# Summing the mask taps inside the convolution that makes r0

## The diff under test

The stage `mt_` is gone. The convolution `d0_` takes the tap weights and a new tensor of taps, and makes the taps from its own output tile while that lies in SBUF. Unit k's tile is multiplied two units later, between the two halves of `mids`: eight matmuls of 64 rows by 32 columns, 512 elements each, into the first bank pair of `ends`, which is free between the join of unit k+1 and the `ends` product of unit k+2 that goes there; that product is moved behind the other one and waits until ACT has copied the taps out. ACT makes two copies of 128x512 a unit; the SP queue issues eight stores of 24 partitions by 4 rows of 130 for unit k-5 behind the store of unit k-3, and the last two units' taps after the loop. The tensor of taps is now stored by image with 24 planes (18 used), its border rows are zeroed with those of other tensors in an earlier stage, and `mk_` loads it with 36 transfers on two queues where there were 18 on one.

```diff
+        tap_w = sb("tap_w", [P, 32]) if taps is not None else None
+        tap = [sb(f"tap{k}", [P, 2, 4, W + 2]) for k in range(2)] if taps is not None else None
...
+            def store_taps(k):
+                p, r0 = units[k]
+                sp.wait_ge(taps_copied, 2 * (k + 1))
+                for f in range(2):
+                    for m in range(2):
+                        for h in range(2):
+                            at, r = 32 * (2 * m + h), 1 + r0 + f * RB + 4 * h
+                            sp.dma_start(taps[1][2 * p + m, :, r:r + 4, :], tap[k % 2][at:at + TAPS_OUT, f])\
+                              .then_inc(taps_stored[k % 2], 16)
...
             for k in range(NU + 3):
...
                 if there(k - 3):
                     store(k - 3)
+                if taps is not None and there(k - 5):
+                    store_taps(k - 5)
+            if taps is not None:
+                for k in range(NU - 2, NU):
+                    store_taps(k)
+                for e in range(2):
+                    sp.wait_ge(taps_stored[e], 128 * (NU // 2))
...
+            def sum_taps(k):
+                pe.wait_ge(done, k + 1)
+                for m in range(2):
+                    for h in range(2):
+                        for f in range(2):
+                            at = 32 * (2 * m + h)
+                            acc = ends[at:at + 32, f, 0, :].rearrange("c (r w) -> c r w", w=W)
+                            mm = nc.tensor.matmul(acc, tap_w[half(f), :], out[k % 2][half(f), m, 4 * h:4 * h + 4, pad:pad + W],
+                                                  start=True, stop=True)
+                mm.then_inc(taps_summed, 1)
...
-                products(k, mids, (1, 2)).then_inc(mids_summed, 1)
+                if taps is not None and k >= 2:
+                    products(k, mids, (1, None))
+                    pe.wait_ge(joined, 2 * k)
+                    sum_taps(k - 2)
+                    products(k, mids, (None, 2)).then_inc(mids_summed, 1)
+                else:
+                    products(k, mids, (1, 2)).then_inc(mids_summed, 1)
...
-                products(k, ends, (0, 3)).then_inc(ends_summed, 1)
+                if taps is not None:
+                    products(k, ends, (None, 3))
+                    reach(pe, taps_copied, 2 * (k - 1))
+                    products(k, ends, (0, None)).then_inc(ends_summed, 1)
+                else:
+                    products(k, ends, (0, 3)).then_inc(ends_summed, 1)
+            if taps is not None:
+                for k in range(NU - 2, NU):
+                    pe.wait_ge(joined, 2 * NU)
+                    reach(pe, taps_copied, 2 * k)
+                    sum_taps(k)
...
+            def copy_taps(k):
+                act.wait_ge(taps_summed, k + 1)
+                reach(act, taps_stored[k % 2], 128 * (k // 2))
+                act.wait_ge(taps_zeroed, 2)
+                for f in range(2):
+                    act.activation(tap[k % 2][:, f, :, 1:W + 1], ends[:, f, 0, :].rearrange("c (r w) -> c r w", w=W), ACT.Copy)                       .then_inc(taps_copied, 1)
+
             for k in range(NU + 1):
+                if taps is not None and there(k - 2) and there(k):
+                    copy_taps(k - 2)
                 if there(k):
                     copy(k)
...
+            if taps is not None:
+                for k in range(NU - 2, NU):
+                    copy_taps(k)
...
                 dve.wait_ge(ends_summed, k + 1)
                 dve.wait_ge(mixed, 2 * (k + 1))
                 reach(dve, stored[k % 2], 64 * (k // 2))
+                if taps is not None:
+                    reach(dve, taps_summed, k - 1)
...
-def mask_taps(nc, name, src, weights, taps):
...
+        def load_taps(queue, p):
+            for k, (dh, dw) in enumerate(TAPS):
+                for m in range(2):
+                    both = t[k][:, p].rearrange("h (g m) w -> h g m w", m=2)[:, :, m, :]
+                    queue.dma_start(both, taps[2 * p + m, 2 * k:2 * k + 2, dh:dh + H, dw:dw + W].rearrange("g h w -> h g w"))\
+                         .then_inc(loaded, 16)
...
-            for k, (dh, dw) in enumerate(TAPS):
-                for p in range(PAIRS):
-                    sp.dma_start(t[k][:, p], taps[p, 4 * k:4 * k + 4, dh:dh + H, dw:dw + W].rearrange("m h w -> h m w"))\
-                      .then_inc(loaded, 16)
+            load_taps(sp, 0)
...
+            load_taps(act, 1)
...
-        conv3x3(nc, "d0_", [dec[3]], a.d0_w, r0, 1, S0, ACT.Identity, 1.0, raw("d0_b"), add=a.x)
-
-        mask_taps(nc, "mt_", r0, a.mask_w, taps)
+        conv3x3(nc, "d0_", [dec[3]], a.d0_w, r0, 1, S0, ACT.Identity, 1.0, raw("d0_b"), add=a.x, taps=(a.mask_w, taps))
```

More of the change, by code:

```diff
@@ L17 @@
 BANK = 512
+TAPS_OUT = 24
 TAPS = [(dh, dw) for dh in range(3) for dw in range(3)]
@@ L170, in _, with conv3x3 @@
             then(dve.tensor_tensor(n.gauss[:, 4:6], tmp[:, 4:6], tmp[:, 0:2], ALU.mult))
-def conv3x3(nc, name, srcs, weights, dst, pad, size, func, scale, bias, mul=None, add=None, relu_after=False, grown_from=None):
+def conv3x3(nc, name, srcs, weights, dst, pad, size, func, scale, bias, mul=None, add=None, relu_after=False, grown_from=None, taps=None):
     H = W = size
@@ L215, in conv3x3 @@
                                       *[f"{nm}_{k}" for nm in ("extra_loaded", "stored", "low_loaded") for k in range(2)],
-                                      "edges_made", "low_quarter_made", "columns_made", "wide_quarter_made", "slab_grown", "widths_zeroed"))
+                                      "edges_made", "low_quarter_made", "columns_made", "wide_quarter_made", "slab_grown", "widths_zeroed", "tap_w_loaded", "taps_summed", "taps_copied", "taps_stored_0", "taps_stored_1", "taps_zeroed"))
         (block, w_loaded, w_step, zeroed, v_made, last_v, mids_summed, ends_summed, copied, mixed, joined, scaled, multiplied, added,
@@ L220, in conv3x3 @@
         low_loaded = v[19 + SLABS:21 + SLABS]
-        edged, quartered, widened, wide_quartered, grown, widths_zeroed = v[21 + SLABS:]
+        edged, quartered, widened, wide_quartered, grown, widths_zeroed, tap_w_loaded, taps_summed, taps_copied = v[21 + SLABS:30 + SLABS]
+        taps_stored, taps_zeroed = v[30 + SLABS:32 + SLABS], v[32 + SLABS]
         done = relued if relu_after else added if add is not None else multiplied if mul is not None else scaled
@@ L284, in _ @@
             sp.dma_start(raw[:].rearrange("c s a b o -> c (s a b) o"), weights).then_inc(w_loaded, 16)
+            if taps is not None:
+                sp.dma_start(tap_w[:], taps[0]).then_inc(tap_w_loaded, 16)
             for k in range(NU + 3):
@@ L312, in products @@
                 for q, j in enumerate(js):
+                    if j is None:
+                        continue
                     for s in range(ns):
@@ L320, in products @@
                 return mm
+            def sum_taps(k):
[8 more added lines that the diff above has]
+                mm.then_inc(taps_summed, 1)
             pe.wait_ge(w_step, 4)
+            if taps is not None:
+                pe.wait_ge(tap_w_loaded, 16)
             for k in range(NU):
@@ L458, in _ @@
                    .then_inc(w_step, 1)
+            if taps is not None:
+                for k in range(2):
+                    dve.memset(tap[k][:], 0.0).then_inc(taps_zeroed, 1)
             if pad:
@@ L1841, in _ @@
             dve.memset(kept[:], 0.0).then_inc(step, 1)
-            dve.wait_ge(loaded, START + 16 * (1 + 9 * PAIRS))
+            dve.wait_ge(loaded, START + 16 * (1 + 9 * IMG))
             for k in range(1, 9):
@@ L2220, in network @@
     r0 = dram("r0", [PAIRS, P, S0 + 2, S0 + 2])
-    taps = dram("taps", [PAIRS, 36, S0 + 2, S0 + 2])
+    taps = dram("taps", [IMG, TAPS_OUT, S0 + 2, S0 + 2])
     gates = dram("gates", [PAIRS, 4, S0 + 2, S0 + 2])
@@ L2228, in network @@
     n.padded = [(hx[0], 3)]
-    n.padded_later = ([(t, 3) for t in hx[1:]] + [(t, 1) for t in skip + [dec[3], r0, r1a]] + [(gates, 1)])
+    n.padded_later = ([(t, 3) for t in hx[1:]] + [(t, 1) for t in skip + [dec[3], r0, r1a]] + [(gates, 1), (taps, 1)])
     flat = lambda t: t.rearrange("p c h w -> p c (h w)")
@@ L2395 @@
     arrays["mask_b"] = np.broadcast_to(np.stack([M("mask1_b")[0], M("mask2_b")[0]]), (P, 2))
-    mask_w = np.zeros((P, 36), np.float32)
+    mask_w = np.zeros((P, 32), np.float32)
     for t, (dh, dw) in enumerate(TAPS):
         for k in range(2):
-            for m in range(2):
-                mask_w[m * C:(m + 1) * C, 4 * t + 2 * k + m] = M(f"mask{k + 1}_w")[0, :, dh, dw]
+            mask_w[:, 2 * t + k] = both(M(f"mask{k + 1}_w")[0, :, dh, dw])
     arrays["mask_w"] = mask_w
```

## The program it belongs to

```python
residual = _conv(d, p['d0_w'], p['d0_b'], 1)
r0 = x + residual
# layer 1: a mask is a 3x3 convolution of r0 from 64 channels to one, twice (two weights)
mask_k = _conv(r0, mask_k_w, 1) + mask_k_b      # k = 1, 2
# sigmoid, kept where it is at least THRESH, smoothed with a 3x3 Gaussian: it multiplies conv_k's output
```

## The kernel as it stood

| what | value |
|---|---|
| time, median of 3 runs (lowest to highest) | 7110.15 us (7098.16 to 7116.1) |
| time of the profiled execution | 7107.61 us |
| its span | 7105.8 us |
| PE busy over the span | 5198.2 us (73%) |
| DVE busy over the span | 5158.4 us (73%) |
| ACT busy over the span | 4308.1 us (61%) |
| POOL busy over the span | 4059.8 us (57%) |
| moved by DMA | 773.57 MB, mean 109 GB/s |
| first matmul of `mids` in two units of `d0_` that follow each other | 5489.03 and 5500.09 us |
| first transfer of `mt_` | 5588.62 us |
| first transfer of `mk_` | 5685.59 us |
| DVE's first addition of taps in `mk_` | 5705.20 us |

### Its profile

How to read it: one execution, slowest core, us unless ns; L and a number is a source line. 1 busy time by engine, 2 the same in 40 slices (tenths; PEclk the granted TensorE clock), 3 DMA queues, 4 the chain that set the end, 5 groups by cost and what they waited for, 6 DMA issues and landing times. The chain is left out here.

```text
span 7105.8 us, 87974 instructions
## 1 busy us (share of the span) xinstructions
PE 5198.2 (73%) x29814; PEld 1856.2 (26%) x30006; DVE 5158.4 (73%) x5831; ACT 4308.1 (61%) x4626; POOL 4059.8 (57%) x1520
## 2 busy tenths in 40 slices
PE   8896777777777777699767775325798757688897
PEld 3672111111111111123411112112233223264462
DVE  4114999999999999956289975535685356697796
ACT  2224999999999999877189972111122312345657
POOL 7562999999999999700089932104577356400000
PEclk9998999999999999999899998757899979899898
DMA  6567211231101000066610032312346779944445
GB/s 198 173 198 232 28 24 24 33 39 36 36 36 72 36 36 36 29 193 199 130 49 13 1 101 67 52 32 74 109 124 203 243 217 269 259 116 151 162 127 199
DMA packets 832114, 773.57 MB, mean 109 GB/s; under 512 B 448402, under 2 KB 712360, under 8 KB 809720
## 3 DMA queue, kind: packets, MB, share of 16 engines
q1 hardware_dynamic: 789368, 755.53, 37.2%
q10 hardware_dynamic: 42368, 13.17, 0.9%
HBM read 487.18 MB, written 281.36 MB: 108 GB/s over the span
## 5 line engine op out<-in xcount | busy, mean ns | idle before, releaser
L1370 POOL TENSOR_TENSOR ag_D<-ag_X 128x2048 f32<-128x2048 f32 (+15 forms) x920 | 2819.2, 3092 | 791.1 <-DMA ag_X<-h 727.0
L1434 PE MATMUL ag_slot<-ag_S,ag_w 128*128 128x512 bf16 x4770 | 1454.9, 384 | 825.4 <-DVE ag_J L1474 738.6
L1484 DVE SCALAR_TENSOR_TENSOR ag_J<-ag_slot,ag_J 128x1024 f32<-128x1024 f32 (+11 forms) x1660 | 1460.8, 932 | 0.0
L1474 DVE TENSOR_TENSOR ag_J<-ag_J,ag_slot 128x1024 f32<-128x1024 f32 x1220 | 1431.9, 1215 | 35.4 <-PE ag_slot L1434 2.8
L1401 ACT ACTIVATE ag_slot<-ag_D 128x1024 f32<-128x1024 f32 x1240 | 1271.0, 1025 | 115.0 <-DVE ag_J L1484 44.0
L1385 ACT ACTIVATE ag_A<-ag_D 128x2048 f32<-128x2048 f32 x620 | 1174.1, 1894 | 0.0
L1434 PEld LDWEIGHTS ag_slot<-ag_S,ag_w 128*128 128x128 bf16 x4960 | 281.8, 97 | 2216.2 <-DVE ag_J L1474 1319.2
L1427 PE MATMUL ag_dist<-ag_A,ag_given 128*32 128x512 f32 x4960 | 662.3, 606 | 23.5
L307 POOL TENSOR_TENSOR c_v<-c_slab 128x1152 f32<-128x1152 f32 x128 | 299.5, 2373 | 308.8 <-DMA c_slab<-r 194.8
L1393 ACT ACTIVATE ag_S<-ag_dist,ag_limit 128x512 bf16<-128x512 f32 x620 | 471.3, 760 | 1.7 <-PE ag_dist L1427 1.7
L318 PE MATMUL dc_mids<-dc_v,dc_w_sum 64*64 64x512 f32 (+2 forms) x2304 | 232.6, 560 | 135.3 <-DVE dc_w_sum L457 135.2
(11 more groups left out here) (225 smaller groups left out, 8326.5 us busy)
## 6 DMA issues: line engine op xcount, KB each, us to landing
ag_X<-h SPq DMA_DIRECT2D x18, 2048.0 KB, 16.4
xj<-ag_J SPq DMA_DIRECT2D x18, 2048.0 KB, 7.6
c_mul<-gated SPq DMA_DIRECT2D x128, 256.0 KB, 9.2
wa_x<-r SPq DMA_DIRECT2D x128, 256.0 KB, 2.9
u<-wa_x SPq DMA_DIRECT2D x128, 256.0 KB, 2.4
mn_x<-u SPq DMA_DIRECT2D x64, 512.0 KB, 5.4
cpe_band<-in_band SPq DMA_DIRECT2D x16, 1792.0 KB, 8.0
gr_hj<-h SPq DMA_DIRECT2D x168, 128.0 KB, 2.8
```

The lines of the kernel that those rows point to most:

```text
L1370: pool.tensor_tensor(self.tile_part(self.d[u % self.DEPTH][:], u, piece), self.span(g, axis, there, there + hi - lo), self.span(g, axis, l ...
L1434: mm = self.nc.tensor.matmul(self.slot[v % self.SLOTS][:, b, :], self.w[:, weights + 2 * h + b, :], self.s[u % 3][:], start=False, stop=Tr ...
L1474: dve.tensor_tensor(best, best, new, ALU.max).then_inc(self.dve_steps, 1)
L1484: dve.scalar_tensor_tensor(out=best, in0=self.slot_part(v, lo, hi), scalar=-1.0, in1=best, op0=ALU.mult, op1=ALU.max)\
```

## Forecast, written ahead of the run

In the convolution that makes r0 nothing has much room (PE 98.15 and POOL 96.66 of 100 us, DMA share 1.02), so added work lengthens units. 7110 - 97 + 19 + 11 - 2 = 7041 us, range 7018 to 7072, 8 times in 10.

## Timing with the edit

Faster: a run takes 1.0% less time than it did.

The changed kernel takes 7033.57 us (median of 4 runs, 7025.67 to 7049.69) against 7110.88 us before: a ratio of 0.9898, 95% interval 0.9882 to 0.9913, that is 62 to 84 us less, with 77.3 us between the medians. The profiled execution took 7040.12 us with a span of 7038.2 us. The forecast was 7041 us.

A forecast was written before the change was run, and what follows sets the result against it.

The forecast's parts named there:

- the whole stage would come off the path: Stage of taps, between convolution and masks: runs alone, so removing it takes about 97 us off, all of it serial.
- 19 for its units: Convolution that makes r0: the added work lengthens its sixteen units by 1.2 us each, 19 us in all.
- 11 for its tail: End of that convolution: three units of taps behind r0's last store, 24 issues at 0.34 us and the landing, 11 us.
- 1.2 us a unit: Each unit of the convolution that makes r0: added products and transfers overlap and lengthen it by 1.2 us.
- the added transfers: DMA in that convolution: 0.40 MB more on 3.3 MB a unit, at 314 GB/s 1.3 us.
- the products on TensorE: PE in that convolution: eight short products a unit, estimated at 0.45 to 0.9 us from four of a batch's 48 matmuls.
- ACT's evictions have room: ACT in that convolution: its two added evictions have room; no time was charged for them.
- one way to a slower kernel: SP queue: stores at 0.73 us each, in a loop with load and addition, 5.9 us a unit, about 7125 us; slower: 0.02.
- its 2.7 us a unit: SP queue: eight more stores at 0.34 us, 2.7 us a unit, absorbed by its wait for DVE's addition.
- the 2 of the forecast: Masks' stage: loading the same bytes over two queues gains perhaps 2 us.

## Afterwards

### Why the prediction was right

**What the kernel gained.** The main cause is that a stage which ran alone is gone: 97.0 us between its first transfer and the masks' first, with nothing of another stage in it. With its work put into the convolution and the stage kept, the kernel took 7143.81 us, and the stage still 95.2 us; without it the kernel took 7033.57 us. The prediction said that the whole stage would come off the path, and that is what was measured.

**What it gave back.** The convolution that makes r0 grew by 35.3 us, from 196.6 to 231.9 us, against a forecast of 30 (19 for its units, 11 for its tail). The measured parts are 26.2 and 9.0 us. With the masks' 2.3 us the touched stretches make -64.0 us, against -69 in the forecast. The medians of the runs differ by 77.3 us, with an interval of 62 to 84. The 13 us between the two readings are not accounted for: the stretches that the change does not touch scatter by more than that from trace to trace (the last one from 1350.1 to 1373.3 us). So that the time came within 8 us of the forecast is partly luck; the stretches show how good its terms were.

**The term that was too small: 1.2 us a unit.** The prediction put the added transfers at 1.3 us (0.40 MB at the 314 GB/s that the stretch showed), the products on TensorE at 0.45 to 0.9 us, let them overlap and took 1.2. The mean unit grew by 1.77 us.

The transfers were priced too low. With the stores put in alone, and no products, the third to the fifth unit, which ran before the stores told, stayed at 10.6 us each, and the ten behind them went from 10.68 to 12.50 us: 1.82 us for the 0.40 MB, or 219 GB/s where 314 had been charged. The mean over these 13, 1.40 us, looks like the forecast only because it takes in units without stores. With a third more bytes in the same eight stores the ten units took 12.90 us, beside 12.72 and 12.83 in two traces with the smaller stores, so the bytes alone do not set the price. What does stays open: the larger stores also covered 32 partitions in place of 24, and no run changed the number of stores. In two of the ten units of the run with the stores alone TensorE also ran at a lower clock for a part of a batch, which may hold some of the 1.82 us.

The products took 1.02 us, near the upper estimate, but by two errors that nearly cancel. The prediction counted eight of the 48 records of a batch; eight f32 products are 16 records. At the batch's price (48 records in 5.15 us) these would have been 1.72 us, and they passed faster than that.

The two overlap as the prediction said. Without stores the products lengthen a unit by 0.8 us, to 11.48, and TensorE is then busy for 100 of 100 us. With stores and products together, and four tap tiles in place of two, the ten units take 12.35 us, no more than the 12.50 with the stores alone. There a unit is as long as the longer of the two, and that is the transfers.

**What the prediction had not seen.** It said that ACT's evictions have room. They have room in busy time, but each copy must find a tap tile whose store has landed, and the store goes out behind those of r0 on one queue: ACT waited 41.7 us for that, in 12 waits. Four tiles in place of two took the wait away and shortened the convolution by only 3.3 us (231.9 to 228.6), because DVE then waited 34.2 us for the transfers of x; the whole kernel took 7036.33 us, no less than the 7033.57 with two. The wait was here mostly the shape that full transfers take, not a cost of its own.

**The stores as issues.** The prediction named one way to a slower kernel: eight issues of 0.73 us each in a serial loop with DVE's addition. It did not come. The median issue took 0.37 us, eight of them held the queue for 3.4 to 5.3 us a unit, and in the ten units with stores the queue still waited 24.6 us for DVE's additions (40.2 before). So that wait took them up, as the forecast said, though at more than its 2.7 us a unit. The tail came out at +9.0 us for the forecast 11, with 24 issues in 10.78 us behind the last store of r0.

**The masks.** Loading the taps over two queues gained 1.2 us until the first addition (19.6 to 18.4 us after the stage's first transfer) and 2.3 us over the stage, about the 2 of the forecast. The Trainium skill, DMA: Bandwidth & Descriptors, section Issuing engines are not separate DMA queues, states that transfers started by several engines run on the same DMA engines and that this saves only issue time. The 1.2 us agree: the same bytes were issued over 10.7 us in place of 14.9. But their layout and the number of transfers changed with the queues, so no run shows the queues alone.

### What to carry to other kernels

A small stage that runs between two barriers was worth its whole length here, even though its work lengthened the stage that took it in: 97 us went and 35 came back. To price the taking in, find what is full there (here DMA at a share of 1.00 to 1.02). Charge the added bytes at the rate that the stretch shows only as a lower bound when they go in small transfers: 1.3 us a unit were charged so and 1.82 measured. Work on an engine that is nearly as full counts only where it is the longer of the two. Read the units with the new load apart from those without it; a mean over both hid the difference. Before giving a wait for a buffer more buffers, ask what its transfer waits for: where the transfers were full, most of the wait turned up somewhere else.

### What was not expected of the hardware

Stores of 48.8 KB, 24 partitions each, cost more than their bytes in a stretch whose transfers were already full: eight of them, 0.40 MB, lengthened a unit by 1.82 us, 219 GB/s, while the stretch as a whole moved 301 GB/s (307 before). Eight stores of 65 KB from 32 partitions lengthened it by 0.18 us more at most, little for a third more bytes. The Trainium skill, DMA: Bandwidth & Descriptors, section Bandwidth, calls transfers under 64 KB descriptor-dominated; the two measurements point the same way, but no run here moved the same bytes in fewer stores.
